# Two graph layers in one kernel: other row blocks in the first layer, and the second layer's first head projected inside the first layer's end

**Profiler page.** How to read it: one execution, slowest core, us unless ns; L and a number is a source line. 1 busy time by engine, 2 the same in 40 slices (tenths; PEclk the granted TensorE clock), 3 DMA queues, 4 the chain that set the end, 5 groups by cost and what they waited for, 6 DMA issues and landing times.

```text
span 2159.3 us, 37764 instructions
## 1 busy us (share of the span) xinstructions
PE 2094.3 (97%) x14608; PEld 1944.2 (90%) x14608; DVE 1898.3 (88%) x2523; ACT 1014.8 (47%) x1431; POOL 703.9 (33%) x666
## 2 busy tenths in 40 slices
PE   7999978999999999999999999999999999999997
PEld 6999967888999999999999999999999999999987
DVE  6999968899989898989889888988898989898898
ACT  4788742334444444344434443444434444444345
POOL 1444447667321332124211422143213321332101
PEclk9999989999999999999999999999999999999999
DMA  3544246444323332223223322233223322332220
GB/s 105 201 156 156 77 178 215 146 160 162 118 93 99 107 126 91 102 100 122 98 98 103 121 99 98 98 118 109 97 98 113 118 93 97 108 120 93 85 92 30
DMA packets 93474, 248.32 MB, mean 115 GB/s; under 512 B 13665, under 2 KB 37473, under 8 KB 91137
## 3 DMA queue, kind: packets, MB, share of 16 engines
q1 hardware_dynamic: 71728, 176.74, 24.2%
q0 software_dynamic: 20528, 68.31, 9.4%
q10 hardware_dynamic: 1056, 1.05, 0.2%
HBM read 208.29 MB, written 37.77 MB: 114 GB/s over the span
## 4 chain that ended last, share of the span: by engine, by line
PE 74%; DVE 7%; issue 3%; ACT 0%; POOL 0%; DVEq 0%; ACTq 0%
PE l_acc L1039 10%; PE l_acc L1041 10%; PE l_acc L1040 10%; PE l_score L985 10%; PE l_score L987 10%; PE l_score L986 10%; PE l_extra L985 5%; PE l_extra L987 5%; PE l_extra L986 5%; DVE l_pt_lo L1216 1%; DVE l_ring L1356 1%; DVE xt L1356 1%; DVE l_run L1306 1%; DVE l_ring L1293 1%; DVE xt L1293 0%
## 5 line engine op out<-in xcount | busy, mean ns | idle before, releaser
L1039 PE MATMUL l_acc<-l_vp_hi,l_pt_hi 128*128 128x258 f32 x1984 | 562.9, 284 | 6.4 <-DVE l_pt_lo L1216 3.4
L1041 PE MATMUL l_acc<-l_vp_hi,l_pt_lo 128*128 128x258 f32 x1984 | 559.3, 282 | 0.0
L1040 PE MATMUL l_acc<-l_vp_lo,l_pt_hi 128*128 128x256 f32 x1984 | 556.7, 281 | 0.0
L899 POOL TENSOR_TENSOR l_w_lo<-w_raw,l_w_hi 128x512 fp32r<-128x512 f32 x182 | 284.4, 1563 | 819.3 <-ACT l_w_hi L1090 817.9
L1110 ACT ACTIVATE l_ring<-l_ring 128x1024 f32<-128x1024 f32 x163 | 172.9, 1061 | 538.5 <-DVE l_ring L1356 538.5
L985 PE MATMUL l_score<-l_qt_hi,l_kt_hi 128*128 128x512 f32 x1024 | 408.1, 398 | 7.3 <-DVE l_ring L1293 5.3
L987 PE MATMUL l_score<-l_qt_hi,l_kt_lo 128*128 128x512 f32 x1024 | 405.1, 396 | 0.0
L986 PE MATMUL l_score<-l_qt_lo,l_kt_hi 128*128 128x512 f32 x1024 | 404.7, 395 | 0.0
L1039 PEld LDWEIGHTS l_acc<-l_vp_hi,l_pt_hi 128*128 128x128 f32 x1984 | 374.3, 189 | 11.7 <-DVE l_pt_lo L1216 4.8
L1040 PEld LDWEIGHTS l_acc<-l_vp_lo,l_pt_hi 128*128 128x128 f32 x1984 | 376.3, 190 | 3.2
L1041 PEld LDWEIGHTS l_acc<-l_vp_hi,l_pt_lo 128*128 128x128 f32 x1984 | 374.6, 189 | 0.0
(11 more groups left out here) (244 smaller groups left out, 4335.0 us busy)
## 6 DMA issues: line engine op xcount, KB each, us to landing
l_bias_t<-bias_scratch SPq DMA_DIRECT2D x224, 512.0 KB, 3.2
l_adj_n<-in_adj_dram SPq DMA_DIRECT2D x8, 2048.0 KB, 8.1
at_scratch<-l_raw SPq DMA_DIRECT2D x64, 256.0 KB, 2.1
l_bias_t<-at_scratch SPq DMA_DIRECT2D x32, 512.0 KB, 3.7
bias_scratch<-l_bias_t POOLq DMA_DIRECT2D x32, 512.0 KB, 3.5
w_raw<-in_L_gnn_Wv_dram POOLq DMA_DIRECT2D x64, 256.0 KB, 3.3
w_raw<-in_L_gnn_Wq_dram POOLq DMA_DIRECT2D x62, 256.0 KB, 3.3
w_raw<-in_L_gnn_Wk_dram POOLq DMA_DIRECT2D x56, 256.0 KB, 3.3
```

The source lines that it names most:

```text
L899: nc.gpsimd.tensor_tensor(lo, w_raw_tile(w), hi.bitcast(f32), ALU.subtract).then_inc(w_lo_pool, 1)
L1039: nc.tensor.matmul(o[:, 0:VW], pt_hi[p % 2][:, rc, rows], v_hi, start=first, stop=False)
L1040: nc.tensor.matmul(o[:, 0:D], pt_hi[p % 2][:, rc, rows], v_lo, start=False, stop=False)
L1041: return nc.tensor.matmul(o[:, 0:VW], pt_lo[p % 2][:, rc, rows], v_hi, start=False, stop=end)
```

**Old kernel.**

| what | us |
|---|---|
| median of 3 runs | 2163.94 (2160.29 to 2164.96) |
| the profiled execution: its own time | 2161.47 |
| its span in the profile | 2159.3 |
| TensorE busy | 2094.3 (97%) |
| VectorE busy | 1898.3 (88%) |
| ScalarE busy | 1014.8 (47%) |
| GpSimd busy | 703.9 (33%) |

**Computes.**

```python
# layer 0
type_sum = adj @ x
attn_a = sigmoid(concat([type_sum, x], 1) @ Wa.T + ba)      # attn_b likewise
h = x @ W_sa
scores = (h @ a_sa[0, :256])[:, None] + (h @ a_sa[0, 256:])[None, :]
e = where(adj != 0, exp(-leaky_relu(scores, 0.01)), 0)
x_a = (e / (sum(e, 1, keepdims=True) + 1e-5)) @ h
x_b = adj @ (x @ W_gcnb) + b_gcnb
x1 = layernorm(x + sigmoid(attn_a * x_a + attn_b * x_b))
# layer 1, 8 heads; head h holds rows 256*h to 256*h+255 of x1, reshaped
q = (x1 @ Wq).reshape(8, 2048, 256); k, v likewise
a = einsum('hnd,hmd->hnm', q, k) / 16 + adj + adj
a = where(adj == 0, -1e6, a); a = softmax(a); a = where(adj == 0, 0, a)
out = layernorm(x1 + (a @ v).transpose(1, 0, 2).reshape(2048, 2048) @ Wout)
```

**Patch.** The rows of block t of layer 0 become those of one half of the rows (the first 1024 for t = 0 to 3), two of every eight, so that the first 256 rows of x1 exist after block 3. With that the loads of adjacency and gates, the columns of scores, the addressing of queries, of `y` and of the output change; a bias tile of the first 32 steps is loaded by two transfers with runs of 256 numbers in place of one with runs of 512.

The first head's ten projections leave layer 1. In layer 0, their weights are loaded over the adjacency tile once the last block but one is transposed (two query chunks after the last mask), split by ScalarE (`head_w_high`) and GpSimd (after its loop) into the tiles of `g` and `at_lo`, once all products with `g` are done; TensorE makes the products (`head_product`) between the transposes of x1, and ScalarE and VectorE split them (`head_high`, `head_low`) inside the drain's steps and behind it. The first bias tile is loaded in layer 0. Layer 1 starts with its first mask, which has a tile of its own, and the first count of masked keys moves into step 0.

```diff
...
-        adj_v = g["adj"].rearrange("(rc p c) m -> c p rc m", rc=RC, p=P)
...
+        adj_v = g["adj"].rearrange("(rc p b o) m -> rc b p o m", rc=RC, p=P, o=RC)
...
+            for t in range(C * JP):
+                store(t)
+                block = t // JP
+                if t % JP == JP - 1 and block + 2 < C:
+                    sp.wait_ge(t_full, t + 1)
+                    sp.sem_inc(sp_tick)
+                    load_block(block + 2)
+                if t == (C - 2) * JP - 1:
+                    for i in range(2):
+                        sp.dma_start(g["w_raw"][i][:], wq[:, :, (2 + i) * D:(3 + i) * D]).then_inc(g["w_first"][i], 16)
+                    sp.dma_start(g["wo_raw"][:], g["wout"][0:D, :].rearrange("(k p) n -> p k n", p=P)).then_inc(g["wo_first"], 16)
+                if t == (C - 1) * JP - 1:
+
+                    sp.wait_ge(t_full, t + 1)
+                    sp.sem_inc(sp_tick)
+                    for w in range(C):
+                        sp.dma_start(head_raw[w], wk[:, :, w * D:(w + 1) * D]).then_inc(head_in[w], 16)
+                    for i in range(RAWS):
+                        sp.wait_ge(raw_stored[i], 16 * ((C // RC + 1) * JP // RAWS))
                         sp.sem_inc(sp_tick)
-                        sp.dma_start(adj_n[par][:], adj_v[bass.ds(it * 2 + 2 + par, 1)].rearrange(
-                            "o p rc m -> (o p) rc m")).then_inc(adj_in[par], 16)
-
+                    for r in range(RC):
+                        sp.dma_start(g["bias_t0"][:].rearrange("p k (r i) -> p k r i", r=RC)[:, :, r, :], bias_v[0, 0][:, :, r, :]).then_inc(g["bias_first"], 16)
+            sp.wait_ge(et_lo_ready, C * JP)
+            sp.sem_inc(sp_tick)
             for i in range(2):
-                sp.dma_start(g["w_raw"][i][:], g["wk"].rearrange("(k p) n -> p k n", p=P)[:, :, i * D:(i + 1) * D]).then_inc(g["w_first"][i], 16)
-            sp.dma_start(g["wo_raw"][:], g["wout"][0:D, :].rearrange("(k p) n -> p k n", p=P)).then_inc(g["wo_first"], 16)
-            for t in range(TURN):
-                c = C - 2 + t // JP
-                store(slice(c, c + 1), t, (C // 2 - 1) * TURN + t + 1)
+                sp.dma_start(head_raw[C + i], wq[:, :, i * D:(i + 1) * D]).then_inc(head_in[C + i], 16)
...
             turns(pool, body)
+
+            for w in range(HEAD):
+                pool.wait_ge(head_w_hi, w + 1)
+                hi, lo = head_w[w]
+                nc.gpsimd.tensor_tensor(lo, head_raw[w], hi.bitcast(f32), ALU.subtract).then_inc(head_w_lo, 1)
...
+            def turn_x1(n):
+                kt, rc, ch = X1T[n]
+                pe.wait_ge(x1_ready, rc * (C // RC) + 2 * ch + 2)
+                if n in (4, 5):
+                    pe.wait_ge(ph_copied, C)
+                if n in (6, 7):
+                    pe.wait_ge(x1t_act, n - 5)
+                for i in range(4):
+                    last = nc.tensor.transpose(bank[X1T_BANK[n]][:, i * P:(i + 1) * P], xn[:, rc, 4 * ch + i, kt * P:(kt + 1) * P], ident[:])
+                last.then_inc(x1t_full, 1)
+
+            def head_product(w):
+                pe.wait_ge(head_w_lo, w + 1)
+                if w < 2:
+                    pe.wait_ge(xh_split, 1)
+                elif w < len(HEAD_BANK):
+                    pe.wait_ge(x1t_dve, w - 1)
+                else:
+                    pe.wait_ge(head_free, w - len(HEAD_BANK) + 1)
+                o = bank[HEAD_BANK[w % len(HEAD_BANK)]]
+                hi, lo = head_w[w]
+                for i in range(KT):
+                    cols = slice(i * P, (i + 1) * P)
+                    for kt in range(KT):
+                        last = three(o[:, i * R:(i + 1) * R], hi[:, kt, cols], lo[:, kt, cols], xh_hi[:, kt, :], xh_lo[:, kt, :], kt == 0, kt == KT - 1)
+                last.then_inc(head_full, 1)
+
+
             pe.wait_ge(e_masked, C * JP)
             pe.wait_ge(pg_copied, C)
-            pe.wait_ge(ph_copied, C)
-            for blocks in ([0, 1, 2, 3], [4, 5, 6], [7]):
-                pe.wait_ge(x1_ready, blocks[-1] + 1)
-                for n, (kt, rc, ch) in enumerate(x1t_order()):
-                    for i in range(4):
-                        if 4 * ch + i in blocks:
-                            last = nc.tensor.transpose(x1t_bank(n)[:, i * P:(i + 1) * P], xn[:, rc, 4 * ch + i, kt * P:(kt + 1) * P], ident[:])
-                    if ch == blocks[-1] // 4 and blocks[-1] % 4 == 3:
-                        last.then_inc(x1t_full, 1)
+            pe.wait_ge(x1_ready, C // RC)
+            for kt in range(KT):
+                for c in range(C):
+                    last = nc.tensor.transpose(bank[4][:, (kt * C + c) * HP:(kt * C + c + 1) * HP], xn[0:HP, 0, c, kt * P:(kt + 1) * P], ident[0:HP, 0:HP])
+            last.then_inc(head_turned, 1)
+            for n in range(4):
+                turn_x1(n)
+            for w in range(2):
+                head_product(w)
+            for n in (4, 5):
+                turn_x1(n)
+            for w in range(2, C):
+                head_product(w)
+            for n in (6, 7):
+                turn_x1(n)
+            for w in range(C, HEAD):
+                head_product(w)
...
+
+            def head_w_high(w):
+                act.wait_ge(head_in[w], 16)
+                act.wait_ge(g_done, C * JP)
+                nc.scalar.copy(head_w[w][0], head_raw[w]).then_inc(head_w_hi, 1)
+
+            def head_high(w):
+                act.wait_ge(head_full, w + 1)
+                if w < C:
+                    nc.scalar.copy(head_dst(w, g["kt_hi"], g["qt0_hi"]), head_out(w)).then_inc(head_hi, 1)
+                else:
+                    nc.scalar.mul(head_dst(w, g["kt_hi"], g["qt0_hi"]), head_out(w), D ** -0.5 / 2).then_inc(head_hi, 1)
+
+            def keep_x1t(n):
+                act.wait_ge(x1t_full, n + 1)
+                nc.scalar.copy(xt_dst(xt, *X1T[n]), bank[X1T_BANK[n]][:].rearrange("x (c p) -> x c p", c=4)).then_inc(x1t_act, 1)
+
+            def first_head(s):
+
+                if s == 3:
+                    for w in range(7):
+                        head_w_high(w)
+                if s == 5:
+                    act.wait_ge(head_turned, 1)
+                    nc.scalar.copy(xh_hi.rearrange("x k (p c) -> x k c p", c=C), bank[4][:].rearrange("x (k c p) -> x k c p", k=KT, c=C)).then_inc(xh_hi_ready, 1)
+                if s == 7:
+                    head_w_high(7)
+                    head_high(0)
+                if s == 9:
+                    head_high(1)
+                if s == 11:
+                    head_high(2)
+                    for n in X1T_ACT[:2]:
+                        keep_x1t(n)
+                    head_w_high(8)
+                if s == 12:
+                    head_high(3)
+                if s == 14:
+                    head_high(4)
+                    head_w_high(9)
...
+                    if turn.kind == "drain":
+                        first_head(s)
 
             turns(act, body)
 
-            for n in range(0, XT_SLOTS, 2):
-                act.wait_ge(x1t_full, n + 1)
-                nc.scalar.copy(xt_dst(xt, *x1t_order()[n]), x1t_bank(n)[:].rearrange("x (c p) -> x c p", c=4)).then_inc(x1t_ready, 1)
+            for w in range(5, C):
+                head_high(w)
+            keep_x1t(X1T_ACT[2])
+            for w in range(C, HEAD):
+                head_high(w)
...
+
+            def keep_x1t(n):
+                dve.wait_ge(x1t_full, n + 1)
+                nc.vector.tensor_copy(xt_dst(xt, *X1T[n]), bank[X1T_BANK[n]][:].rearrange("x (c p) -> x c p", c=4)).then_inc(x1t_dve, 1)
+
+            def head_low(w):
+                dve.wait_ge(head_hi, w + 1)
+                hi, lo = head_dst(w, g["kt_hi"], g["qt0_hi"]), head_dst(w, g["kt_lo"], g["qt0_lo"])
+                if w < C:
+
+                    dve.wait_ge(head_w_lo, w - w % 2 + 2)
+                    nc.vector.tensor_tensor(lo, head_out(w), hi.bitcast(f32), ALU.subtract).then_inc(head_free, 1)
+                else:
+                    nc.vector.scalar_tensor_tensor(out=lo, in0=head_out(w), scalar=D ** -0.5 / 2, in1=hi.bitcast(f32),
+                                                   op0=ALU.mult, op1=ALU.subtract).then_inc(head_free, 1)
+
+            def first_head(s):
+
+                if s == 6:
+                    dve.wait_ge(xh_hi_ready, 1)
+                    nc.vector.tensor_tensor(xh_lo.rearrange("x k (p c) -> x k c p", c=C), bank[4][:].rearrange("x (k c p) -> x k c p", k=KT, c=C),
+                                            xh_hi.rearrange("x k (p c) -> x k c p", c=C).bitcast(f32), ALU.subtract).then_inc(xh_split, 1)
+                    keep_x1t(0)
+                if s == 7:
+                    keep_x1t(1)
+                if s == 8:
+                    keep_x1t(2)
+                    head_low(0)
+                if s == 10:
+                    keep_x1t(3)
+                    head_low(1)
+                if s in (12, 13):
+                    head_low(s - 10)
...
+                    if turn.kind == "drain":
```

(149 more changed lines are left out.)

90 lines of the change are left out of this document (40 added, 50 removed).

**Forecast.** The prediction took a chain of small steps where the layers meet, paced by GpSimd in layer 1, as the bound, not TensorE. Second mask addition 9.3 us earlier, later pace kept: 2163.9 - 9.4 = 2154.5 us, range 2147 to 2161.

**Outcome.** Change in run time: -0.58%.

| | before | after |
|---|---|---|
| median of four runs each, us | 2163.69 | 2150.91 (2148.38 to 2151.78) |
| ratio, 95% interval | | 0.9942 (0.9927 to 0.9958) |
| profiled execution: its own time | 2161.47 | 2151.78 |
| its span in the profile | 2159.3 | 2150.0 |
| TensorE busy | 2094.3 (97%) | 2090.9 (97%) |

A forecast was written before the change was run, and what follows sets the result against it.

The forecast's parts named there:

- the path between the layers: Between layers: GpSimd's chain paces layer 1; second mask addition starts at about 298.5 us in place of 307.8, 9.3 earlier.
- the price of interleaving: Last block's epilogue in the drain: ScalarE's copies and splits between its links cost 6 us more, x1 complete at 287.5.
- ten weight copies: ScalarE in the drain: they sit between the epilogue's links, with product splits and x1 copies; together 6 us more.
- layer 1's start: After x1: last transposes and a copy (2 us), two query products (2.9), their splits (1.3); start at about 293.5 us.
- keep their pace: Layer 1 after the second mask addition: later steps run as before, so the 9.3 us lead is the gain.
- the other side: Drain and first steps: interleaved waits stall 20 us instead of 6, shorter bias-load runs slow steps, 2168 us; slower 0.08.

**Why the prediction was right, and which term it lacked.**

The main cause: the first head's ten projections, which kept layer 1's first score 25.3 us behind the last row of x1, now run in gaps of layer 0's last epilogue. The first score comes 5.7 us after x1 and 12.5 us earlier in all, and about 9 of the 12.8 us come from that. With the same projections moved ahead but put behind the epilogue's steps, the kernel took 2162.78 us beside 2162.84 of the kernel before, and that with the faster query tiles that are told of below: at the fifth of its 32 blocks of queries it was 3.9 us behind the kernel before. So moving the projections gains nothing, and overlapping them with the epilogue does.

- *Right: the path between the layers.* The prediction said that GpSimd's chain of mask additions and weight splits paces the first steps of layer 1, so that the gain is by how much its second mask addition comes earlier. It forecast 298.5 us in place of 307.8; it was 299.23, 8.6 us earlier. Two steps on the lead was 8.8 us. With padding that gives the query tiles the start that they had before, the lead was 8.1 us from the fifth of the 32 blocks to the last.
- *Right in size: the price of interleaving.* It was estimated at 6 us on the epilogue (x1 complete at 287.5) and was 7.0 (288.64). The ten weight copies were named first among its causes, but ScalarE's first seven (3.73 us) fell into time in which it had waited for the last products (3.44 us). The price came from elsewhere: 3.9 us by the last block's gates, among work of VectorE on x1's split and copies and its slow normalisation, and about 2 us at the end, where copies on ScalarE held up the load of its function table (286.18 in place of 278.19). VectorE's normalisation of two tiles took 2.76 us while GpSimd split weights, against 0.73 us for the same pair with GpSimd idle; with the work behind the epilogue, where GpSimd's first split began during the pair, it took 1.77. The Trainium skill ("SBUF — State Buffer", section "SBUF: two separate sides") says that VectorE, in some of its modes, and GpSimd share a pair of memory ports that whichever starts first holds for a whole instruction; the trace agrees with that, with 2.76 against 0.73 us. The prediction had put no price on what GpSimd's splits do to VectorE.
- *Right in size, in part by luck: layer 1's start.* Forecast 293.5 us, measured 294.35 (the forecast's own terms add up to 293.7, and its gain of 9.3 us was taken off as 9.4). The prediction then let the second mask addition wait some 5 us for the output weights and a bias tile, and it was 4.9 (294.35 to 299.23). But GpSimd's own first mask addition and store, which this sum left out, ended at 299.21, and the second mask was ready at 299.09: two paths of nearly the same length, of which the forecast had one.
- *The term that it lacked.* It let the later steps "keep their pace". They didn't: in every second block of 512 queries the score products took 0.229 instead of 0.2325 us, because the change happens to place those blocks' query tiles 128 bytes lower in each partition, counted modulo 512 bytes. Padding that put them back gave 2153.97 us in place of 2150.91; padding that gave the other blocks' tiles the same start gave 2146.89. So 3 to 4 of the 12.8 us are the tiles' place (3.1 by these medians; the lead over the kernel before, in the profiled executions, grows by 3.5 from the fifth block to the last) and about 9 the projections and rows; 9.4 had been forecast for these.
- *Not what happened: the other side.* The prediction's way to a slower kernel was a drain stalled by 20 us by the interleaved waits, with slow bias loads. The stall was 7.0 us. One wait for a bias tile was seen (4.28 us on VectorE at 312.59), and it didn't hold GpSimd's chain up, which was occupied until 313.87.
- *Not the rows, in the main.* The row blocks alone, with the projections left in layer 1, took 2161.28 us beside 2162.84 (ratio 0.9988, 0.9979 to 0.9997), so by themselves they give some 1.6 us (0.6 to 4.5 by that interval). What they do besides is make the first 256 rows of x1 exist four blocks early, without which nothing could move.

Open: whether the better start is good in itself, or because the keys' tiles, read by the same products, start at the same place modulo 512. That wasn't tried.

**What to carry to other kernels.**

Where a short chain on two engines ends a phase and the next phase begins with independent work on the others, find which data that work needs and order the first phase so that they exist early; then put the work among the chain's steps, since the same work behind the chain gained nothing here. Price what shares an engine or a port with the chain (7 us here) against the whole start that it hides (25 us to 6), and follow the gain to the engine that paces what comes next. Look for the idle time of each engine in the chain first: work that fitted into a wait cost next to nothing here (seven weight copies of 3.73 us in all), and the same engine's work just ahead of a link held it up (2 us at the load of its function table). When tiles move in memory, compare the spacing of the products that read them: a change of place can pay a quarter of what one takes for the gain of something else.

**What the runs showed of the hardware that was not expected.**

A TensorE product of 512 moving columns in float32r took 0.2325 us a piece with the moving tile starting 128 bytes past the keys' tiles in each partition, counted modulo 512 bytes, and 0.229 us with it starting where they do. The kernel has 3072 products of scores; with both pairs of query tiles at the better start it took 2146.89 us, against 2153.97 with both at the worse.
